# An attention and feed-forward kernel on eight cores: the front's key chunks in another order, the late key splits on VectorE

### What is the reference?

```python
def _L0_attn_a_ref(x, Wq, bq, Wk, bk, Wv, bv, Wp, bp):   # x is the layer-normed input
    q = to_heads(x @ Wq + bq)
    k = to_heads(x @ Wk + bk)
    v = to_heads(x @ Wv + bv)
    q = _rope(q)          # x * cos + x_rot * sin
    k = _rope(k)
    scores = jnp.einsum('bhic,bhjc->bhij', q, k) / np.sqrt(HD)
    attn = jax.nn.softmax(scores, axis=-1)
    out = jnp.einsum('bhij,bhjc->bhic', attn, v)
    ...
x = x + _L0_attn_a_ref(_layernorm(x), ...)
x = x + _L0_ffn_ref(_layernorm(x), ...)
x = x + _L0_attn_b_ref(_layernorm(x), ...)
x = x + _L0_ffn_ref(_layernorm(x), ...)
```

### What does the change do?

The two key products of a chunk, swapped and plain, now each count on `k_ready`, so that VectorE's rotary of the swapped one can run before the plain one is there. VectorE does the swapped rotary of chunk 0 ahead of the statistics of chunk 3, and the plain one behind them. Normalisation of chunk 3 is halved between GpSimd and ScalarE like the others. The rest and low parts of chunks 2 and 3 are both made by VectorE, behind all rotary work; GpSimd keeps chunks 0 and 1. ScalarE and TensorE follow another order of calls; the fills of stacked queries and keys stand behind the last mid part.

```diff
@@ -93,8 +93,6 @@
 STACK_BANKS = (0, 1, 0, 1)
 V_BANKS = (6, 2, 3, 2)
 V_HALF = TILES // 2
-
-LAST_K_STEPS = 4
 
 FILLS = 7
 
@@ -294,9 +292,9 @@
         (turned, xnT_ready, k_ready, v_ready, v_copied, rope_half, k_roped, q_ready, q_half, q_roped) = map(sem, (
             "turned", "xnT_ready", "k_ready", "v_ready", "v_copied", "rope_half", "k_roped", "q_ready", "q_half",
             "q_roped"))
+        k_rest_late, k_low_late = sem("k_rest_late"), sem("k_low_late")
         (k_high, k_rest, k_mid, k_low, q_high, q_rest, q_mid, q_low) = map(sem, (
             "k_high", "k_rest", "k_mid", "k_low", "q_high", "q_rest", "q_mid", "q_low"))
-        last_k_split = sem("last_k_split")
         (qh_ready, qh_step, qbd_ready, hs_ready, h_max_ready, h_top_ready, hp_ready, h_out_ready, h_rden_ready, h_quot_ready, halo_done) = map(sem, (
             "qh_ready", "qh_step", "qbd_ready", "hs_ready", "h_max_ready", "h_top_ready", "hp_ready", "h_out_ready",
             "h_rden_ready", "h_quot_ready", "halo_done"))
@@ -341,6 +339,9 @@
         def parts_of(part, c):
             return k_parts[:, part, c % HALVES, c // HALVES, :]
 
+        def late_rest(c):
+            return rest[:, 0, :] if c == 2 else work[:, 2, :]
+
         def acc_strips(pair):
             return bank(ACC_BANK, (pair % 2) * OWN, (pair % 2 + 1) * OWN)
 
@@ -406,8 +407,8 @@
                     sp.dma_start(qst[a + first:a + first + n * HD, PE_STACKED:, :],
                                  q_scratch[:, 0:n, PE_STACKED:, :]).then_inc(q_stacked, 16)
 
-            sp.wait_ge(k_low, CHUNKS - 1)
-            sp.wait_ge(last_k_split, LAST_K_STEPS)
+            sp.wait_ge(k_low, HALVES)
+            sp.wait_ge(k_low_late, HALVES)
             for h in range(PE_STACKED, H):
                 stack_k(sp, h, 1)
             sp.dma_start(w_late[:].rearrange("p k n -> p (k n)"), w_late_in).then_inc(late_loaded, 16)
@@ -433,7 +434,7 @@
             for c in range(CHUNKS):
                 pool.wait_ge(x_loaded[c], 16)
                 pool.wait_ge(shift_ready, c + 1)
-                for n in range(c * TPC, c * TPC + (TPC // 2 if c < CHUNKS - 1 else TPC)):
+                for n in range(c * TPC, c * TPC + TPC // 2):
                     last = pool.tensor_scalar(xn[:, n, :], x[:, n, :], rstd[:, n:n + 1], shift[:, n:n + 1],
                                               ALU.mult, ALU.add)
                 last.then_inc(xn_ready[c], 1)
@@ -441,10 +442,6 @@
             def k_rest_part(c):
                 cs = slice(c * CHUNK, (c + 1) * CHUNK)
                 pool.wait_ge(k_high, c + 1)
-                if c >= 2:
-
-                    pool.wait_ge(k_mid, c - 1)
-                    pool.wait_ge(k_low, c - 1)
                 pool.tensor_tensor(rest[:, c % 2, :], kf[:, cs], parts_of(0, c), ALU.subtract).then_inc(k_rest, 1)
 
             def k_low_part(c):
@@ -471,10 +468,8 @@
             k_rest_part(1)
             q_low_part()
             k_low_part(1)
-            k_rest_part(2)
-            k_low_part(2)
-            pool.wait_ge(k_low, CHUNKS - 1)
-            pool.wait_ge(last_k_split, LAST_K_STEPS)
+            pool.wait_ge(k_low, HALVES)
+            pool.wait_ge(k_low_late, HALVES)
             stack_k(pool, PE_STACKED, 0)
             stack_k(pool, PE_STACKED + 1, 0)
             pool.tensor_copy(ident_b[:], ident).then_inc(ident_ready, 1)
@@ -600,8 +595,12 @@
                 act.copy(parts_of(0, c), kf[:, cs]).then_inc(k_high, 1)
 
             def k_mid_part(c):
-                act.wait_ge(k_rest, c + 1)
-                act.copy(parts_of(1, c), rest[:, c % 2, :]).then_inc(k_mid, 1)
+                if c < HALVES:
+                    act.wait_ge(k_rest, c + 1)
+                    act.copy(parts_of(1, c), rest[:, c % 2, :]).then_inc(k_mid, 1)
+                else:
+                    act.wait_ge(k_rest_late, c - HALVES + 1)
+                    act.copy(parts_of(1, c), late_rest(c)).then_inc(k_mid, 1)
 
             def q_high_part():
 
@@ -639,43 +638,36 @@
                                           scale=rstd[:, n:n + 1])
                 last.then_inc(xn_ready[c], 1)
 
-            def last_high_part():
-                act.wait_ge(k_roped, CHUNKS)
-                act.copy(parts_of(0, CHUNKS - 1), kf[:, (CHUNKS - 1) * CHUNK:]).then_inc(last_k_split, 1)
-
-            def last_mid_part():
-                act.wait_ge(last_k_split, 2)
-                act.copy(parts_of(1, CHUNKS - 1), work[:, 2, :]).then_inc(last_k_split, 1)
-
             deviation(0)
             normalise(0)
             deviation(1)
             copy_turned(0)
             normalise(1)
             deviation(2)
+            copy_turned(1)
             normalise(2)
             deviation(3)
-            copy_turned(1)
             preload(1, ACT.Exp)
             copy_turned(2)
             act.wait_ge(cols_loaded, 16)
             k_high_part(0)
+            normalise(3)
+            k_mid_part(0)
             copy_turned(3)
-            k_mid_part(0)
+            k_high_part(1)
             q_high_part()
-            k_high_part(1)
-            q_mid_part()
             copy_v(0)
             k_mid_part(1)
+            q_mid_part()
             k_high_part(2)
-            fill_q()
             act.wait_ge(qh_ready, 1)
             act.activation(qh[:, 0, :], bank(1, 0, HALO), ACT.Identity, bias=col(BQ))
             act.activation(qh[:, 1, :], bank(1, HALO, 2 * HALO), ACT.Identity, bias=col(BQ_SWAP)).then_inc(qh_step, 1)
-            last_high_part()
+            k_high_part(3)
+            k_mid_part(2)
+            k_mid_part(3)
+            fill_q()
             fill_k(0, 0)
-            last_mid_part()
-            k_mid_part(2)
             copy_v(1)
             copy_v(2)
             fill_k(0, 1)
@@ -844,14 +836,18 @@
                 dve.scalar_tensor_tensor(out=shift[:, ts], in0=mv[:, ts, 0], scalar=-1.0, in1=rstd[:, ts],
                                          op0=ALU.mult, op1=ALU.mult).then_inc(shift_ready, 1)
 
-            def rope_k(c):
-                dve.wait_ge(k_ready, c + 1)
+            def rope_swapped(c):
+                dve.wait_ge(k_ready, 2 * c + 1)
                 dve.wait_ge(trig_loaded[c], 16)
-                a, b = bank(2 + c % 2), work[:, c % 2, :]
+                b = work[:, c % 2, :]
                 if c >= 2:
                     dve.wait_ge(k_roped, c - 1)
                 dve.scalar_tensor_tensor(out=b, in0=bank(4 + c % 2), scalar=col(BK_SWAP), in1=trig[:, c, 1, :],
                                          op0=ALU.add, op1=ALU.mult).then_inc(rope_half, 1)
+
+            def rope_straight(c):
+                a, b = bank(2 + c % 2), work[:, c % 2, :]
+                dve.wait_ge(k_ready, 2 * c + 2)
                 dve.scalar_tensor_tensor(out=a, in0=a, scalar=col(BK), in1=trig[:, c, 0, :],
                                          op0=ALU.add, op1=ALU.mult).then_inc(rope_half, 1)
                 dve.wait_ge(rope_half, 2 * (c + 1))
@@ -865,18 +861,17 @@
                 dve.scalar_tensor_tensor(out=b, in0=bank(7, OWN), scalar=col(BQ_SWAP), in1=trig[:, 0, 1, 0:OWN],
                                          op0=ALU.add, op1=ALU.mult).then_inc(q_half, 1)
 
-            last_cs = slice((CHUNKS - 1) * CHUNK, CHUNKS * CHUNK)
-
-            def last_rest_part():
-
-                dve.wait_ge(q_low, 1)
-                dve.wait_ge(last_k_split, 1)
-                dve.tensor_tensor(work[:, 2, :], kf[:, last_cs], parts_of(0, CHUNKS - 1), ALU.subtract).then_inc(last_k_split, 1)
-
-            def last_low_part():
-                dve.wait_ge(last_k_split, 3)
-                dve.tensor_tensor(parts_of(2, CHUNKS - 1), work[:, 2, :], parts_of(1, CHUNKS - 1),
-                                  ALU.subtract).then_inc(last_k_split, 1)
+            def late_rest_part(c):
+
+                cs = slice(c * CHUNK, (c + 1) * CHUNK)
+                if c == CHUNKS - 1:
+                    dve.wait_ge(q_low, 1)
+                dve.wait_ge(k_high, c + 1)
+                dve.tensor_tensor(late_rest(c), kf[:, cs], parts_of(0, c), ALU.subtract).then_inc(k_rest_late, 1)
+
+            def late_low_part(c):
+                dve.wait_ge(k_mid, c + 1)
+                dve.tensor_tensor(parts_of(2, c), late_rest(c), parts_of(1, c), ALU.subtract).then_inc(k_low_late, 1)
 
             dve.memset(warm_rows.bitcast(F32), 0.0).then_inc(warm_ready, 1)
             dve.memset(v32[:, V_HALF:, :, VW:STRIP], 0.0).then_inc(filled, 1)
@@ -885,19 +880,27 @@
             scales(0)
             statistics(1)
             variances(1)
-            for c in range(2, CHUNKS):
-                statistics(c)
-                scales(c - 1)
-                variances(c)
-            scales(CHUNKS - 1)
+            statistics(2)
+            scales(1)
+            variances(2)
+            scales(2)
             dve.wait_ge(cols_loaded, 16)
-            rope_k(0)
+            rope_swapped(0)
+            statistics(3)
+            variances(3)
+            rope_straight(0)
```

(49 more changed lines are left out.)

### What did one profiled run look like?

One profiled execution on the slowest core, in us unless ns is written; L12 is line 12 of the kernel. 1 busy time (PEld: TensorE's weight loads), 2 busy tenths in 40 slices (PEclk: granted clock), 3 DMA queues, 4 the chain that ended last, 5 costly groups with the idle time before them and its releaser, 6 DMA issues.

```text
span 170.2 us, 3626 instructions; the slowest of 8 cores (168.8 to 170.2 us)
## 1 busy us (share of the span) xinstructions
PE 152.6 (90%) x1333; PEld 71.0 (42%) x1333; DVE 126.8 (75%) x228; ACT 116.8 (69%) x246; POOL 60.2 (35%) x136
## 2 busy tenths in 40 slices
PE   7989787879999999999999999998978999968982
PEld 2355564222433343343333333332333844647551
DVE  6859957898888888979988799891025458999632
ACT  3468784479988997988989989899738335240160
POOL 8547959822443165266534722101100011210000
PEclk9999999999999999999999999999999987999999
DMA  4996025445434453122112200000000000000001
GB/s 147 242 317 235 9 67 150 88 60 71 72 48 72 68 131 121 14 27 23 12 15 23 27 2 0 4 2 0 4 0 0 4 0 0 0 0 0 4 0 31
DMA packets 5652, 8.90 MB, mean 52 GB/s; under 512 B 1966, under 2 KB 3136, under 8 KB 5632
## 3 DMA queue, kind: packets, MB, share of 16 engines
q1 hardware_dynamic: 3636, 7.09, 16.1%
q0 software_dynamic: 1568, 1.38, 7.2%
q10 hardware_dynamic: 432, 0.20, 0.5%
HBM read 5.59 MB, written 0.33 MB: 35 GB/s over the span
## 4 chain that ended last, share of the span: by engine, by line
PE 52%; DVE 15%; ACT 14%; POOL 7%; issue 5%; DMA 4%; SPq 1%; DVEq 0%; ACTq 0%
PE psum L1371 17%; PE psum L1354 10%; PE psum L1318 9%; ACT probs L719 6%; DMA x<-in_x 4%; ACT L581 2%; PE psum L1336 2%; PE psum L1380 2%; POOL kst L371 2%; PE psum L1445 1%; DVE probs L1056 1%; DVE probs L1072 1%; POOL k_parts L452 1%; DVE probs L1075 1%; DVE probs L1057 1%
## 5 line engine op out<-in xcount | busy, mean ns | idle before, releaser
L934 DVE TENSOR_REDUCE mpart<-psum 128x1 f32<-128x1024 f32 x64 | 75.8, 1218 | 6.9 <-PE psum L1318 6.5
L719 ACT ACTIVATE probs<-psum 128x512 f32<-128x512 f32 x128 | 69.6, 596 | 8.9 <-PE psum L1354 6.4
L1371 PE MATMUL psum<-probs,v 128*32 128x256 f32 x512 | 40.0, 390 | 0.0
L1354 PE MATMUL psum<-qmx,kst 50*128 50x256 bf16 x256 | 25.0, 270 | 1.4 <-ACT probs L719 0.5
L1318 PE MATMUL psum<-kst,qst 50*128 50x512 bf16 x128 | 24.6, 386 | 0.3 <-ACT kst L624 0.2
L371 POOL DMA_DIRECT2D kst<-k_parts x42 | 24.4, 589 | 0.6 <-DMA kst<-k_parts 0.3
L503 POOL CAST nmax_p<-nmax 128x4 bf16<-128x4 f32 x16 | 3.2, 200 | 46.5 <-DVE nmax L941 46.5
L1318 PEld LDWEIGHTS psum<-kst,qst 50*128 50x128 bf16 x128 | 6.1, 93 | 25.2 <-issue 22.3
L1371 PEld LDWEIGHTS psum<-probs,v 128*32 128x32 f32 x512 | 10.8, 108 | 12.4 <-issue 10.7
L1354 PEld LDWEIGHTS psum<-qmx,kst 50*128 50x128 bf16 x256 | 9.7, 93 | 12.1 <-ACT probs L719 6.3
L581 ACT ACT_TABLE_LOAD x8 | 10.3, 1283 | 2.2 <-issue 2.1
(11 more groups left out here) (206 smaller groups left out, 209.6 us busy)
## 6 DMA issues: line engine op xcount, KB each, us to landing
probs<-in_trig SPq DMA_DIRECT2D x4, 512.0 KB, 9.6
x<-in_x SPq DMA_DIRECT2D x4, 256.0 KB, 4.8
w_late<-in_w_late SPq DMA_DIRECT2D x1, 832.0 KB, 5.5
kst<-k_parts POOLq DMA_DIRECT2D x14, 48.0 KB, 2.7
kst<-k_parts SPq DMA_DIRECT2D x14, 48.0 KB
kst<-k_parts POOLq DMA_DIRECT2D x14, 32.0 KB, 2.7
kst<-k_parts SPq DMA_DIRECT2D x14, 32.0 KB
qst<-q_scratch SPq DMA_DIRECT2D x2, 168.0 KB
```

The costliest lines, as they stand in the source:

```text
L719: act.activation(probs[:, (h // 2) % 2, h % 2, KT_ITEM * g:KT_ITEM * (g + 1), :].rearrange("p t n -> p (t n)"), bank(n % SLOTS), ACT.Exp, ...
L934: dve.tensor_reduce(mpart[:, h % 2, r % QT, r // QT:r // QT + 1], max_banks(i), AX_X, ALU.max).then_inc(max_taken, 1)
L1354: last = pe.matmul(bank((first + half) % SLOTS)[:, k * OWN:(k + 1) * OWN], kst[a:b, h, t * P:(t + 1) * P], qmx[a:b, h % 2, :], start=True, ...
L1371: last = pe.matmul(acc_strips(pair)[STRIP * s:STRIP * (s + 1), :], v32[:, t, 2 * pair + e, :], probs[:, pair % 2, e, t, :], start=(it == 0 ...
```

### What were the times without the change?

| | before |
|---|---|
| time, median of 3 runs | 172.68 us (172.39 to 173.08) |
| profiled execution, its own time | 172.0 us |
| its span, slowest core (all cores) | 170.2 us (168.8 to 170.2) |
| busy over the span: PE / DVE / ACT / POOL | 90% / 75% / 69% / 35% |
| 0 to 12.5 us, busy: PE / DVE / ACT / POOL | 10.37 / 8.52 / 6.07 / 7.69 us |
| 12.5 to 25.2 us | 11.39 / 10.26 / 10.02 / 9.39 us |
| 25.2 to 36 us | 8.20 / 9.16 / 5.99 / 7.89 us |
| 36 to 100 us | 62.32 / 56.16 / 56.42 / 29.05 us |

### What did the forecast say?

The prediction took the engine relay over four key chunks in the first 32 us as the bound: +1.2 us on the max path less 0.3 slack, about +0.9 us, giving 173.6 us, range 172.0 to 174.8.

### Faster or slower?

Run time went up by 2.0%.

The changed kernel takes 175.97 us (median of 4 runs, 175.31 to 176.56) against 172.53 us for the kernel before on the same chip; the ratio is 1.0199 with a 95% interval of 1.0162 to 1.0235. It is slower by 3.4 us. Its profiled execution took 175.59 us, with spans of 171.3 to 173.8 us (168.8 to 170.2 before).

What follows compares the result with a forecast made beforehand.

Steps and rivals of the forecast that it cites:

- Slower, by a relay that the later stretch can't win back: First 32 us: about +0.9 us net, no room later with TensorE busy 97%; chance of slower 0.46.
- The change of path: Front: the max path, with only some 0.3 us of slack against the GpSimd path, becomes the one that sets the end.
- Statistics of chunk 3 late behind the rotary table, table load late: VectorE statistics at about 11.8 us instead of 9.80, as the table lands at 11.1; ScalarE table load 13.3 instead of 12.59.
- Everything in ScalarE's order slides by 0.7 to 2 us: ScalarE behind the table load: turned chunk 2, first high part, turned chunk 3 and query parts all come 0.7 to 2 us later.
- The price of the relay: Relay between engines over four key chunks, first 32 us: +1.2 us less 0.3 of slack, about +0.9 us.
- max path: First max scores, from stacked keys through ScalarE's evacuation to VectorE's max reductions: first at about 26.6 us, later ones 1.2 late.
- Stacking DMAs 0.7 to 0.8 us sooner: Key stacking, issued from 26.67 us before, starts 0.7 to 0.8 us sooner, the last split part ending at about 25.6 us.
- First key fill at 25.4 us: First key fill, at 23.05 us before, stands behind three casts of 0.62 us and the query fill: 25.4 us.

### Why was the prediction wrong?

The main cause of the measured 3.4 us is the order of work in the front, up to the first matmul of the steady part ("the fold" below). The query's rotary and its parts stand behind those of key chunk 1, and one rotary pass stands ahead of the statistics of chunk 3. With these two orders put back and all else of the change kept, the kernel took 173.78 us, 1.0047 of the kernel before, instead of 1.0199. The rest is the fills of head 0 (ScalarE's copies of the stacked query and key) behind the last mid part: with them put back too it took 172.63 us, 0.9992 of before. What then is left of the change, the halved normalisation, the two counts, the splits on VectorE and small shifts of order, together cost and gain nothing that can be measured. About a third of the fold's delay, 1.26 of 3.55 us, is TensorE at half clock, which the late query brings about.

- **Slower, by a relay that the later stretch can't win back: right.** The forecast was 173.6 us with 172.0 to 174.8 as range; measured were 175.97. From the fold to the end both kernels need 137.3 us on most cores (up to 138.2 before, and none above 137.4 in the changed kernel), so every microsecond lost in the front arrives at the end. The change of path came as forecast too: on the slowest core the chain that sets the end goes over GpSimd's stacking DMAs before, and over TensorE and the max matmuls after.
- **Statistics of chunk 3 late behind the rotary table, table load late: right.** The statistics were forecast at about 11.8 us and came at 11.94 on the slowest core, the table load at 13.3 and came at 13.57.
- **"Everything in ScalarE's order slides by 0.7 to 2 us": the step that failed, in what it left out.** The slide was reckoned with TensorE at one speed, so its clock was a term put at nothing. The last query part reached TensorE 2.35 us later in the mean, while TensorE's own work ahead of it was done; TensorE stood idle for 2.1 us instead of 0.6 to 1.1 us, and on seven of eight cores the granted clock then fell to 0.50 (1.2 GHz). The values product took 2.08 us instead of 1.16 on five of the eight cores; on the slowest core it lies on the chain that sets the end. With twelve extra matmuls in TensorE's waits ahead of the query and key gathers, all else unchanged, the clock stayed at 1.00, the fold came 1.26 us sooner in the mean and the kernel took 174.84 us. The Trainium skill, page "TensorE: Matmul & The Clock Gate", Part 1, says that a clock gate sets the array's clock by how busy TensorE has been of late, 2.4 GHz when busy and 1.2 GHz when idle. The trace agrees in both levels.
- **The price of the relay: the term of the sum that was too small.** For the max path 1.2 us were put down, less 0.3 of slack, and VectorE's first max reduction was forecast at 26.6 us; it came at 28.27 us in the mean. With the clock held at 1.00 the fold was still 2.3 us late (34.30 against 32.01 us). The query's work put back takes it to 33.45 us, the statistics of chunk 3 put back too to 32.57 us (without one core whose clock fell early; 32.85 with it), and the fills put back too to 32.15 us. In part the relay's price is VectorE's subtraction of chunk 3: before, it took 0.69 us; beside GpSimd's it took 1.41 us, and GpSimd's 1.60 instead of 1.15. It lies on the chain, since ScalarE's last mid part and both fills wait for it. With the query's work put back, GpSimd's pass starts first and takes 1.16 us, and VectorE's two late subtractions take 1.83 us together instead of 2.30. No run took this overlap away by itself, so its share of the time is read from the chain only. The Trainium skill, page "SBUF — State Buffer", section "Summary: rules for kernel authors", says that when a VectorE operation has two SBUF inputs while a GpSimd operation reads SBUF, the second one to issue blocks until the first finishes. The trace agrees but for 0.14 us of overlap: VectorE's pass, 0.69 us alone, ends 0.54 to 0.55 us behind the end of GpSimd's, in the changed kernel (25.62 us) and with the query put back. Two passes side by side at half speed don't fit: GpSimd's would have had a VectorE pass beside it for 1.45 of its 1.60 us, and have done only 0.87 us of its 1.15.
- **Stacking DMAs 0.7 to 0.8 us sooner: wrong in sign.** They start 0.76 us later in the mean (27.38 against 26.62 us). The last split part, forecast at 25.6 us, came at 26.62 us in the mean: VectorE can subtract only what ScalarE has cast, and ScalarE, in order, waited for chunk 1 and the query first. With the query's work and the statistics put back it came at 25.21 us. Besides, the DMAs start 0.76 us behind the last part where VectorE made it, and 0.31 us where GpSimd made it itself, a handover that the forecast of 0.7 to 0.8 us left at its old size. Within the changed order, with the splits back on GpSimd, the stacking started at 29.35 us, so VectorE's splits did win 2 us there; the order had taken them.
- **First key fill at 25.4 us: right in mechanism, 0.8 us too early.** It came at 26.23 us on the slowest core. Put back ahead of the late parts, on top of the other two orders, it brought the first max matmul 1.4 us forward (1.1 us against cores with full clock) and the ratio from 1.0047 to 0.9992, with intervals that just touch.

### What carries over to other kernels?

In a relay over several in-order engines, look for the operand that TensorE will wait for longest after a reorder, not only for the work that moves: a gap that grows from 1 to 2 us may cost its own length and the slow matmuls behind it. When a pass with two SBUF operands moves from GpSimd to VectorE, see what GpSimd does at that moment. When the last step of a chain moves to another engine, count the handover to the engine that goes on. An engine freed of work wins nothing while the next engine in the relay still takes its calls in an order set for something else.

### What did the runs show of the hardware?

The clock does not fall in the same way on every core: with the same wait of 2.1 us ahead of the query gather, core 7 kept 1.00 throughout, core 4 had 0.72 already from 21 to 25 us, and four cores ran at 0.50 from 25 to 29 us. That makes a span of 22.94 to 25.26 us out of one program's relay, and the time follows the slowest core. Waits of 0.60 to 1.08 us at the same place, on 32 cores (the kernel before, and the three runs with the query's work put back), never brought the clock down from 21 to 33 us in the profiled executions.

Where the half clock falls matters too: with only the statistics put back, core 5 had its low clock within the wait (0.57 from 21 to 25 us, 1.00 behind), and its values product took 1.17 us.

GpSimd starts a DMA 0.76 us behind VectorE's last pass when it waits for that, and 0.31 us behind a pass of its own, on all eight cores of each run. Why is not shown.
